# The silu product of a quantised feed-forward block: transposed by TensorE, or by DMA as bf16 grid values

**Profiler page.** How to read it: one execution, slowest core, us unless ns; L and a number is a source line. 1 busy time by engine, 2 the same in 40 slices (tenths; PEclk the granted TensorE clock), 3 DMA queues, 4 the chain that set the end, 5 groups by cost and what they waited for, 6 DMA issues and landing times.

```text
span 1252.7 us, 21798 instructions
## 1 busy us (share of the span) xinstructions
PE 1224.3 (98%) x7304; PEld 1119.5 (89%) x7304; DVE 1014.9 (81%) x1842; ACT 466.5 (37%) x1142; POOL 145.7 (12%) x239
## 2 busy tenths in 40 slices
PE   6899999999999989999999999999999999999998
PEld 4688888888888879999999999999999999999997
DVE  6899999989999948886887788688778877886875
ACT  3465656565656532222222232222222222322221
POOL 2011111111111100100100010011001000100100
PEclk9899999999999989999999999999999999999999
DMA  6112121211323242010000000000000100010000
GB/s 233 20 51 76 50 75 51 67 59 59 118 84 126 76 164 89 17 35 17 17 29 21 17 17 33 17 17 17 33 17 17 33 17 17 17 33 17 8 17 17
DMA packets 35666, 59.37 MB, mean 47 GB/s; under 512 B 5447, under 2 KB 11087, under 8 KB 35510
## 3 DMA queue, kind: packets, MB, share of 16 engines
q1 hardware_dynamic: 35638, 59.01, 13.9%
HBM read 36.13 MB, written 22.54 MB: 47 GB/s over the span
## 4 chain that ended last, share of the span: by engine, by line
PE 62%; DVE 1%; issue 0%; ACT 0%; DVEq 0%; ACTq 0%
PE g_ps L170 7%; PE g_ps L171 7%; PE g_ps L172 7%; PE u_ps L170 6%; PE u_ps L172 6%; PE u_ps L171 6%; PE d_ps L1108 6%; PE d_ps L1110 6%; PE d_ps L1109 6%; PE hq_ps L1096 3%; PE xn_ps L284 1%; DVE hql L1194 0%; DVE hquant_z L155 0%; DVE hquant_z L150 0%; DVE y L1201 0%
## 5 line engine op out<-in xcount | busy, mean ns | idle before, releaser
L1188 DVE TENSOR_TENSOR hid<-u_ps,silu 128x352 f32<-128x352 f32 x128 | 66.7, 521 | 142.4 <-PE u_ps L172 142.4
L170 PE MATMUL g_ps<-wguh,xnh 128*128 128x352 f32 x512 | 168.0, 328 | 3.7 <-PEq L299 2.2
L170 PE MATMUL u_ps<-wguh,xnh 128*128 128x352 f32 x512 | 167.3, 327 | 0.0
L171 PE MATMUL g_ps<-wgul,xnh 128*128 128x352 f32 x512 | 165.5, 323 | 0.0
L172 PE MATMUL g_ps<-wguh,xnl 128*128 128x352 f32 x512 | 165.3, 323 | 0.0
L172 PE MATMUL u_ps<-wguh,xnl 128*128 128x352 f32 x512 | 164.8, 322 | 0.0
L171 PE MATMUL u_ps<-wgul,xnh 128*128 128x352 f32 x512 | 164.7, 322 | 0.0
L754 ACT ACTIVATE probs<-s_ps,nsmax 128x77 f32<-128x77 f32 x512 | 114.1, 374 | 119.9 <-DVE nsmax L838 119.9
L1144 ACT ACTIVATE silu<-g_ps 128x352 f32<-128x352 f32 x128 | 58.9, 461 | 253.2 <-PE g_ps L172 253.2
L1108 PE MATMUL d_ps<-wd,hqh 128*128 128x512 f32 x352 | 140.3, 398 | 0.0
L1110 PE MATMUL d_ps<-wd,hql 128*128 128x512 f32 x352 | 137.3, 390 | 0.0
(11 more groups left out here) (128 smaller groups left out, 2618.1 us busy)
## 6 DMA issues: line engine op xcount, KB each, us to landing
xin<-in_x_dram SPq DMA_DIRECT2D x32, 256.0 KB, 2.8
x_dram<-x SPq DMA_DIRECT2D x32, 256.0 KB, 2.0
xin<-x_dram SPq DMA_DIRECT2D x32, 256.0 KB, 2.8
out_dram<-y SPq DMA_DIRECT2D x32, 256.0 KB, 2.0
wd_dram<-wd_out SPq DMA_DIRECT2D x11, 512.0 KB, 3.6
wd<-wd_dram SPq DMA_DIRECT2D x1, 5632.0 KB, 17.1
w_in<-in_L_ffn_w_gate_dram SPq DMA_DIRECT2D x11, 256.0 KB, 2.9
w_in<-in_L_ffn_w_up_dram SPq DMA_DIRECT2D x11, 256.0 KB, 2.9
```

The lines of the kernel that those rows point to most:

```text
L170: pe.matmul(out, lh, rh, start=(i == 0), stop=False)
L171: pe.matmul(out, lh, rl, start=False, stop=False)
L1188: dve.tensor_tensor(hid[:, c * GU_N:(c + 1) * GU_N], u_ps[:, c % 2, 0:GU_N], silu[:, c % 2, :], ALU.mult).then_inc(hid_ready, 1)
```

**Timings so far.**

- median of 3 runs: 1253.99 us (1252.86 to 1256.69)
- span of the profiled execution: 1252.7 us
- PE busy in the span: 1224.3 us (98%)
- DVE busy: 1014.9 us (81%)
- ACT busy: 466.5 us (37%)
- stretch 800 to 900 us: PE, DVE, ACT busy: 100.00, 78.59, 27.43 us
- granted clock of PE in that stretch: 1.00 of full
- stretch 1200 to 1253 us: PE, DVE busy: 48.70, 32.69 us
- DMA share of that stretch of 100 us: 0.06

**Task.**

```python
def fp4_quant_dequant(x):                 # blocks of 16 along the last dim
    xb = x.reshape(shape[:-1] + (shape[-1] // 16, 16))
    scale = jnp.maximum(jnp.max(jnp.abs(xb), axis=-1, keepdims=True) / 6.0, 1e-12)
    idx = jnp.searchsorted(_MID, jnp.abs(xb / scale))
    return (_GRID[idx] * jnp.sign(xb / scale) * scale).reshape(shape)   # grid 0, .5, 1, 1.5, 2, 3, 4, 6

def fp4_linear(x, w):
    return jnp.einsum('bsk,nk->bsn', fp4_quant_dequant(x), fp4_quant_dequant(w))

x = x + attention(layernorm(x), ctx, ctx, ...)        # 16 heads, 77 context rows
n = layernorm(x)
h = silu(fp4_linear(n, w_gate)) * fp4_linear(n, w_up) # w_gate, w_up: 1408 x 512
out = x + fp4_linear(h, w_down)                       # w_down: 512 x 1408
```

**Modification.** The product is no longer rescaled before it is transposed. VectorE writes the values of the grid as bf16 (`hg`), a DMA transpose moves them to `hgt`, and the scales go another way: ScalarE puts them in another order, TensorE transposes them in one piece, they are written to DRAM, and eight broadcast loads spread each row over its 16 partitions (`scale_wide`). In the next pass VectorE multiplies the two to `hqf`, ScalarE copies it to `hqh`, and VectorE subtracts to get `hql`. The down projection of a tile comes two passes behind its gate and up, and the residual three. The first tile is no longer quantised in two parts. The last tile keeps the transposes on TensorE, with its halves in the space of the gate and up weights.

```diff
-        hidq = sb("hidq", [P, FF])
+        hqf = sb("hqf", [P, FC, P])
         hqh, hql = sb("hqh", [P, FC, P], F32R), sb("hql", [P, FC, P], F32R)
         y = sb("y", [P, 2, E])
         hquant = Quant(ctx, nc, "hquant", FF)
+        hg = sb("hg", [P, FF], BF16)
+        hgt = sb("hgt", [P, FC, P], BF16)
+        scale_cols = sb("scale_cols", [P, FB])
+        scale_rows = sb("scale_rows", [FB, P])
+        scale_wide = sb("scale_wide", [P, FC, P])
...
+            def scales_out(t):
+                sp.wait_ge(rows_ready, t + 1)
+                sp.dma_start(st_dram.rearrange("b (c k) -> (b c) k", k=P), scale_rows[:]).then_inc(rows_stored, 16)
+            def grid_transposed(t):
+                sp.wait_ge(hquant.grid_ready, t + 1)
+                if reached(t):
+                    sp.wait_ge(hqf_ready, t)
+                sp.dma_start_transpose(hgt[:], hg[:]).then_inc(hgt_loaded, 16)
+            def scales_in(t):
+                sp.wait_ge(rows_stored, 16 * (t + 1))
+                for b in range(P // BLK):
+                    sp.dma_start(scale_wide[b * BLK:(b + 1) * BLK, :, :].rearrange("p c k -> p (c k)"),
+                                 st_dram[b:b + 1, :].to_broadcast([BLK, FF])).then_inc(wide_loaded, 16)
...
+            for a in range(T + 3):
+                if looped(a - 1):
+                    scales_out(a - 1)
+                if valid(a - 3):
+                    store(a - 3)
+                    if a - 3 + RING < T:
+                        f.load(sp, a - 3 + RING, x1_t[a - 3 + RING])
+                if looped(a - 1):
+                    grid_transposed(a - 1)
+                    scales_in(a - 1)
...
-            def transpose_hq(t, g):
-                pe.wait_ge(hq_ready, quantised(t, FIRST_PART if g == 0 else LAST_PART))
-                if reached(NG * t + g - 1):
-                    pe.wait_ge(hql_ready, NG * t + g - 1)
+            def scales_transposed(t):
+                pe.wait_ge(cols_ready, t + 1)
+                if reached(t):
+                    pe.wait_ge(rows_ready, t)
+                pe.transpose(hq_ps[0:FB, 0, 0, :], scale_cols[:], ident[:]).then_inc(rows_done, 1)
...
             def iteration(a):
                 if valid(a):
                     gate(a, 0)
                     up(a, 0)
+                if looped(a - 1):
+                    scales_transposed(a - 1)
+                if valid(a):
                     gate(a, 1)
                     up(a, 1)
                     gate(a, 2)
-                if valid(a):
                     up(a, 2)
-                if valid(a - 1):
-                    transpose_hq(a - 1, 0)
-                if valid(a):
                     gate(a, 3)
-                if valid(a - 1):
-                    transpose_hq(a - 1, 1)
-                if valid(a):
-                    up(a, 3)
                 if valid(a + 1):
                     f.transpose(pe, a + 1)
-                if valid(a - 1):
-                    transpose_hq(a - 1, 2)
-                    down(a - 1)
+                if valid(a):
+                    up(a, 3)
+                if is_end(a - 1):
+                    last_transposed(0)
+                    last_transposed(1)
+                if valid(a - 2):
+                    down(a - 2)
+                if is_end(a - 1):
+                    last_transposed(2)
...
+            def turn_scales(t):
+                act.wait_ge(hquant.scale_ready, t + 1)
+                if reached(t):
+                    act.wait_ge(rows_done, t)
+                act.activation(scale_cols[:].rearrange("p (b c) -> p b c", c=FC),
+                               hquant.scale[:].rearrange("p (c b) -> p b c", c=FC), ACT.Copy).then_inc(cols_ready, 1)
+            def scale_rows_out(t):
+                act.wait_ge(rows_done, t + 1)
+                if reached(t):
+                    act.wait_ge(rows_stored, 16 * t)
+                act.activation(scale_rows[:], hq_ps[0:FB, 0, 0, :], ACT.Copy).then_inc(rows_ready, 1)
+            def hq_high(t):
+                act.wait_ge(hqf_ready, t + 1)
+                if reached(t):
+                    act.wait_ge(down_done, t)
+                act.activation(hqh[:], hqf[:], ACT.Copy).then_inc(hqh_ready, 1)
...
+            def grid(t):
+                dve.wait_ge(hquant.sum_ready, t + 1)
+                if reached(t):
+                    dve.wait_ge(hgt_loaded, 16 * t)
+                dve.scalar_tensor_tensor(out=hg[:], in0=hquant.magic[:], scalar=ULP_FLOOR, in1=hquant.z[:],
+                                         op0=ALU.max, op1=ALU.subtract).then_inc(hquant.grid_ready, 1)
+            def hq_full(t):
+                dve.wait_ge(hgt_loaded, 16 * (t + 1))
+                dve.wait_ge(wide_loaded, 16 * (P // BLK) * (t + 1))
+                dve.tensor_tensor(hqf[:], hgt[:], scale_wide[:], ALU.mult).then_inc(hqf_ready, 1)
+            def hq_low(t):
+                dve.wait_ge(hqh_ready, t + 1)
+                dve.tensor_tensor(hql[:], hqf[:], hqh[:].bitcast(F32), ALU.subtract).then_inc(hql_ready, 1)
...
-                h, x = valid(a - 1), valid(a + 1) and reached(a)
-                part, done = LAST_PART if split(a - 1) else ALL, quantised(a - 1)
+                h, x = looped(a - 1), valid(a + 1) and reached(a)
+                done = a
                 if h:
-                    hquant.block_max(dve, hid[:], part)
+                    hquant.block_max(dve, hid[:])
                 if x:
                     f.norm_stats(dve, a + 1)
                 if h:
-                    hquant.block_scale(dve, done, part=part)
-                    hquant.invert(dve, done, part=part)
-                    hquant.negate(dve, done, part=part)
-                    hquant.divide(dve, done, hid[:], part)
+                    if reached(a - 1):
+                        dve.wait_ge(cols_ready, a - 1)
+                    hquant.block_scale(dve, done)
+                    hquant.invert(dve, done)
+                    hquant.negate(dve, done)
+                    hquant.divide(dve, done, hid[:])
+                if is_end(a - 1):
+                    quantise_last(LAST_PART, T + 1)
+                if looped(a - 2):
+                    hq_full(a - 2)
+                if valid(a - 3):
+                    add_residual(a - 3)
                 if x:
                     f.block_max(dve, a + 1)
                     f.invert(dve, a + 1)
                     f.divide(dve, a + 1)
                 if h:
-                    hquant.make_magic(dve, done, part=part)
-                    hquant.add_magic(dve, done, part=part)
-                if valid(a - 2) and not (h and split(a - 1)):
-                    add_residual(a - 2)
+                    hquant.make_magic(dve, done)
+                    hquant.add_magic(dve, done)
                 if x:
                     xquant.make_magic(dve, PIECES + a + 2)
                 if h:
-                    hquant.take_magic(dve, done, part=part)
+                    grid(a - 1)
                 if x:
                     xquant.add_magic(dve, PIECES + a + 2)
                 if valid(a):
                     gate_times_up(a, 0)
-                if h:
-                    if reached(a - 1):
-                        dve.wait_ge(hqT_done, NG * (a - 1))
-                    hquant.rescale(dve, done, hidq[:], part).then_inc(hq_ready, 1)
-                if valid(a - 2) and h and split(a - 1):
-                    add_residual(a - 2)
                 if x:
                     xquant.take_magic(dve, PIECES + a + 2)
                     f.rescale(dve, a + 1)
                 if valid(a):
                     gate_times_up(a, 1)
-                if split(a):
-                    first = quantised(a, FIRST_PART)
+                if looped(a - 2):
+                    hq_low(a - 2)
+                if valid(a):
+                    gate_times_up(a, 2)
+                if is_end(a):
                     dve.wait_ge(hid_ready, GU * a + 2)
-                    hquant.block_max(dve, hid[:], FIRST_PART)
-                    hquant.block_scale(dve, first, part=FIRST_PART)
-                    hquant.invert(dve, first, part=FIRST_PART)
-                    hquant.negate(dve, first, part=FIRST_PART)
-                    hquant.divide(dve, first, hid[:], FIRST_PART)
-                if valid(a):
-                    gate_times_up(a, 2)
-                if valid(a - 1):
-                    hq_low(a - 1, 0)
-                if split(a):
-                    hquant.make_magic(dve, first, FIRST_PART)
-                    hquant.add_magic(dve, first, FIRST_PART)
-                    hquant.take_magic(dve, first, FIRST_PART)
-                    if reached(a):
-                        dve.wait_ge(hqT_done, NG * a - 1)
-                    hquant.rescale(dve, first, hidq[:], FIRST_PART).then_inc(hq_ready, 1)
-                    if valid(a - 1):
-                        hq_low(a - 1, 1)
+                    dve.wait_ge(cols_ready, END)
+                    quantise_last(FIRST_PART, T)
```

(170 more changed lines are left out.)

4 lines of the change are left out of this document (2 added, 2 removed).

**Effect.** The kernel now needs 1.2% less time.

| | before | after |
|---|---|---|
| median | 1253.75 us (1252.86 to 1256.69, 4 runs) | 1238.63 us (1238.41 to 1239.43, 4 runs) |
| ratio | | 0.9877, 95% interval 0.9863 to 0.9891 |
| span of the profiled execution | 1252.7 us | 1237.0 us |
| one pass in the steady loop | 24.54 us | 23.47 us |
| from the last gate-times-up to the end | 20.2 us | 35.2 us |

The change makes the kernel 15.1 us faster. The forecast was 1228 us; the measured time is 10.6 us above it, inside the range.

What follows compares the result with a forecast made beforehand. TensorE, never idle in the feed-forward stage, was taken as the limit; 33 us from the passes plus 3 at the start less 9 at the end gave 27 us faster, stated as 1228 us, range 1219 to 1295 us.

Steps and rivals of the forecast that it cites:

- a pass would win about 1.1 us on TensorE: Steady feed-forward pass: eleven transposes at 0.11 us leave TensorE, one returns; the pass falls from 24.55 to 23.45 us.
- VectorE would just keep up: Steady pass: first gate-times-up moves from about 13.7 to 15.3 us after the previous tile's last; TensorE wants it at 17.
- the transfers would fit into 15.1 us: Loop of grid write, DMA transpose, eight broadcast loads and next multiply: VectorE's 8.3 us leave 15.1 us for transfers.
- the forecast's bounds of 4 and 12 us: Moving 360 KB and 720 KB: about 12 us at 2.8 us per 256 KB, 4 us at the big load's rate.
- The way to the other side: Slower case: transpose and loads take 19 us, pass 27.3 us, time about 1345 us; chance of slower overall 0.34.
- the rule of the forecast: Transfer loop: VectorE's 8.3 us from multiply to next grid plus transfers set the pass; 19 us of transfers give 27.3.
- about 9 us more at the end: After the last gate and up: two down projections remain, not one, the first waiting for multiply and subtraction; 9 us lost.
- 3 us back: Second pass: one down projection less, but VectorE holds the pass near 20.5 us; 3 us won.
- The 33 us: Steady loop: net 1.1 us saved per pass on TensorE, over the 30 later passes.

**Why the prediction was right in its direction, and too large by 12 us.**

The main cause of the measured outcome: eleven transposes per tile left TensorE, the only limit of the steady loop, and the pass fell from 24.54 to 23.47 us. Over the 27 passes between tiles 3 and 30 that is 29 us. Around the last tiles 17 us were lost, which leaves 12 us in the feed-forward stage. The traces have another 3.7 us ahead of the stage, which no step of the forecast holds. The median fell by 15.1 us (1253.75 to 1238.63, ratio 0.9877, 0.9863 to 0.9891).

- That a pass would win about 1.1 us on TensorE (eleven transposes at 0.11 us go, one comes back) was right: 1.07 us. With eleven transposes put back into the changed kernel its pass grew by 1.36 us and the time by 43.3 us to 1281.97 us. Of the 1.36 us, 1.22 us stand at the transposes, as the forecast priced them. The other 0.14 us stand in four pieces of gate and up behind the transpose of the scales, two of which are 0.08 and 0.10 us longer in one pass of three of the changed kernel and in every pass of this one; why is open.
- That VectorE would just keep up was right. The first gate-times-up of a tile comes 15.3 us after the last of the tile before (815.26 - 800.00), as forecast, TensorE's third up, which needs it, comes 17.1 us after, and in the steady loop TensorE is busy the whole time.
- That the transfers would fit into 15.1 us was right, with about 9.5 us against the forecast's bounds of 4 and 12 us. (The rate of the big load, 17.1 us for 5632 KB, gives 3.3 us, not 4.) The way to the other side was real but not near: with the scales loaded twice the transfers took 16.7 us, the pass 25.0 us, and one execution 1287.87 us. That is the rule of the forecast, the transfers and 8.3 us of VectorE.
- The step that failed is the cost of the last passes, "about 9 us more at the end". It is 17 us: 2.1 us up to the last gate-times-up and 15.0 us behind it (the last stretch, 35.2 us where it was 20.2). The forecast counted one more down projection and a short wait for its operands. Its count, two behind the last gate and up instead of one, is off by one on both sides: the traces have three instead of two, and only the difference was right. It missed three things.
  - The second group of the last tile's transposes stands ahead of the down projection of tile 30, the last but one, and holds it 3 us longer than its operands do; with the order changed alone the last stretch was 3.1 us shorter.
  - The idle gap lets the granted clock fall to 0.50, so that matmuls 0.23 us apart take 0.43 us; with the gap filled and nothing else changed the stretch was 2.7 us shorter.
  - The last projection waits 1.8 us for the residual of the one before and starts 2.3 us after the last three transposes do; with another PSUM bank for it 2.0 us went. With the new order, 14 matmuls that nothing reads in the gap and this bank the stretch was 27.6 us, 7.4 us more than before, about the size of one down projection (7.6 us).
- The 2.1 us up to the last gate-times-up are not TensorE's: it ends the last up at 1198.3 us, and VectorE, which first finishes quantising the first half of the last tile, starts that gate-times-up 3.5 us later. Before, the distance was 0.9 us (1231.58 to 1232.46). No experiment was made on this.
- "3 us back" for the first passes was too much. The pass that has no down projection any more was to take near 20.5 us; from the block maximum of tile 1 to that of tile 2 it takes 22.7 us (24.5 before). The one ahead of it takes 20.2 us where 18.9 were taken. Up to the block maximum of tile 3 the changed kernel does one down projection less (7.6 us), and fewer transposes, but takes 85.3 us from the first gate matmul where 85.4 were taken before. TensorE waits there for the other engines. The waits view of the changed kernel, 474 to 520 us (us in total, times, longest us):

```profile
PE g_ps L171 <- ACT silu L1188: 3.6, 2, 3.1
...
PE g_ps L171 <- ACT xnh L290: 2.9, 2, 1.5
...
PE u_ps L171 <- DVE hid L1252: 1.7, 1, 1.7
```

  The longest, 3.1 us, is for a silu that stands on ScalarE behind the copy of `hqf` and the shift of the input's quantisation. No experiment was made on these passes.
- The 33 us counted 30 passes, where 27 show the saving in full; the rest lies in the first and last stretches above. The forecast's sum, 27 us faster, gives 1227 us from 1253.99; it stated 1228.
- 3.7 us of the difference between the two traces lie ahead of the stage's first gate matmul, in a part of the program that the change does not touch. The changed kernel and six variants of it enter there between 457.8 and 462.1 us, the kernel before at 461.5 us. Why is open. The forecast has no term for it, and without it the measured gain would have been further from the 27 us: as far as the record shows, that part of it is luck.

**What to carry to other kernels.**

Work taken off a saturated engine pays once per pass, but a longer lag between stages is paid once at each end. In this kernel the work that used to fill the waits is missing at the start and stands alone at the end: 0.1 us won in the first passes, 17 us lost in the last. Price the end by walking the last iterations in program order, each engine's queue for itself: what is ahead of the delayed work, what its buffers wait for, and what the clock does in the gap. A transfer that stands inside a loop can be priced by that loop (time from its last reader to its next writer, and its latency) rather than by the queue's share of busy time.

**What the runs showed of the hardware.**

- The DMA transpose of 128 x 1408 bf16 values (352 KB) from SBUF to SBUF lands 4.1 us after its issue (3.8 to 4.6 over 31), and its issue holds the queue of SyncE for 1.35 to 1.9 us. Plain loads take 2.8 us for 256 KB and 17.1 us for 5632 KB. An estimate from these two for 352 KB is 3.1 us on the line between them and 3.9 us if the time of the smaller grows with its size: the transpose is near that, 0.2 to 1.0 us above. The kernel has no plain transfer of this size from SBUF to SBUF to set beside it. The page "Advanced Engine Details and Errata" of the Trainium skill, section "X-Bar Transpose (TRN2)", says that transposing DMAs are as fast as regular ones. The trace agrees roughly, by the 4.1 us beside the estimate of 3.1 to 3.9 us.
- After 6.3 us of idle TensorE the granted clock was 0.50, the 1.2 GHz level. Four transposes took 1.12 us instead of 0.44, and 12 matmuls of 512 columns came 0.43 us apart instead of 0.23. With the last tile's second transposes moved behind the first 12 matmuls of the down projection the idle time was 3.4 us, and the 5 us that hold its end and the matmuls behind it show 0.54. A wait of 3.1 us in the second pass, behind earlier short ones, was followed by eleven matmuls 0.29 us apart instead of 0.16. The page "TensorE: Matmul & The Clock Gate" of the Trainium skill, Part 1, says that the reduced clock is the default and that activity releases it. The trace agrees: with the gap filled the clock is 1.00 throughout.
- Eleven float32 transposes of 128 x 128 in groups of four, four and three between matmuls cost TensorE 1.22 us, 0.11 us each, of which 0.08 us per group stands in the first matmul behind it (0.24 us to the next start instead of 0.16).
- The same 24 matmuls of the second gate and up take 3.89 us in two passes of three and 4.07 us in the third, behind one float32 transpose; what sets the two is not known.
